# Where two cross-attention layers project their queries, keys and values: first queries inside the first keys' stage, second keys and values in the tail, second scores in row halves

## The chip, the cores and the metric

The kernel is one program on eight cores of a Trainium2 chip. Each core works on one batch row of 256 tokens and never speaks to another core; what they share is read only. The time is that of the slowest core, in microseconds (us), as the device counts it. Before the change it was 1107.61 us, the median of 3 runs (1105.79 to 1111.74).

## The reference

Two layers, each a gated cross-attention followed by a gated feed-forward. Each core has x of 256 tokens by 256 channels; 16 heads of 16 channels.

```python
x = x + tanh(g_xattn[0]) * L0_xattn(layernorm(x), ctx)     # ctx: 8 * 1601 = 12808 keys, all batches
x = x + tanh(g_ffn[0])   * L0_ffn(layernorm(x))            # 8 experts, the best 2 by a softmax router
x = x + tanh(g_xattn[1]) * L1_xattn(layernorm(x), ctx[b])  # only the batch's own 1601 keys
x = x + tanh(g_ffn[1])   * L1_ffn(layernorm(x))            # ternary weights, int8-like rows

# L0_xattn: q, k rounded to 127 steps a head, v a column, the softmax to 255 steps
q = fq(((x @ Wq + bq) * scale)); k, v = fq(split(ctx @ Wkv + bkv))
out = fq_unsigned(softmax(q @ k.T)) @ v @ Wp + bp
# L1_xattn: plain float keys and values
q = qdq(x) @ qdq(wq).T + bq;     k, v = split(ctx_b @ wkv.T + bkv)
out = qdq(softmax(q @ k.T * scale) @ v) @ qdq(wp).T + bp
```

## The kernel before

The program is a row of blocks, written out by hand, with one instruction list for each engine and semaphores between the lists. At the end of a block every engine waits for all the others, so a block lasts as long as its longest list. Nothing is reordered by a scheduler: the order in the code is the order on the engine. In the order of time:

- `first_queries_second_keys`: LayerNorm of x, first queries, and the second layer's keys and values (`wkv1` times `cT1`, fp32). Keys, values and queries go to DRAM scratch (`d_k[1]`, `d_v1`, `d_q[0]`). Its DMA list also starts the loads of the next block.
- `first_keys`: 51 groups (`NG`) of two 126-key tiles. TensorE projects a group from fp16 parts (28 matmuls of 256 columns) and, three groups later, turns the rounded keys (`turn`, 8 transposes); VectorE rounds keys; ScalarE takes values out of PSUM and makes fp16 parts; GpSimd makes the low parts. The order on each engine is a fixed loop with lags. TensorE turns group 0 after it has projected group 3, and projects group 4 only then. ScalarE in round g makes the context parts of group g+4, then takes the values of group g.
- `first_values`: rounds the values; loads keys and queries of the first attention.
- `first_attention`: the largest stage. K and Q lie twice, in two row halves of 51 rows (two copies of the high part, one of the low part, three rows for the maximum), so that two key tiles are multiplied at once. Each head has 26 slots; a "ring" of PSUM banks passes pieces of scores to VectorE for the row maximum.
- `project_experts`: output projection, residual, LayerNorm, router, both experts. Beside it, GpSimd zeroes `K_a1`, `Qm_a1`, `Qe_a1` and spreads the second values into `v1_ones`, and the DMA list brings the second keys back from DRAM.
- `second_queries`: LayerNorm, qdq, projection of the second queries, which go to DRAM and come back in the next block, stacked.
- `second_attention`: as the first, but with full 128-row operands: 13 tiles of 128 keys in 4 slots a head, 7 pieces of scores a head (six of 512 keys, one of 65 for both token tiles), `Qm` for the maxima and `Qe` for the exponents. When the pieces of a head are reduced (`m_found`), GpSimd splits the maximum in three fp16 parts (`split_maximum`), TensorE turns them (`("turn", n, 0)`), VectorE copies them into the query rows, and the head's exponents may start. ScalarE also prepares the ternary weights in the gaps.
- `project_gated_ffn`: the last projection and the gated feed-forward.

## Time and profile before

| what | value |
|---|---|
| median of 3 runs | 1107.61 us |
| the profiled execution | 1105.52 us, span 1103.4 us on its slowest core (core 4) |
| spans of the 8 cores | 1097.5 to 1103.4 us |
| TensorE busy | 934.0 us (85%) |
| VectorE busy | 879.1 us (80%) |
| ScalarE busy | 746.6 us (68%) |
| GpSimd busy | 629.1 us (57%) |

The blocks, by the times at which all engines start anew (core 4): `first_queries_second_keys` 0 to 49.0, `first_keys` to 247.9, `first_values` to 286.7, `first_attention` to 866.2, `project_experts` to 929.0, `second_queries` to 950.5, `second_attention` to 1064.9, `project_gated_ffn` to the end.

```profile
span 1103.4 us, 26282 instructions; the slowest of 8 cores (1097.5 to 1103.4 us)
PE   5599999975559999999999999999998576499954
DVE  2579999979898999999999999999973444388745
ACT  3258888876217888888888888888888321076943
POOL 3366666640117888888888888888889820011100
PEclk9789999986659999999999999999999768599975
```

A digit is the busy share of one of 40 slices of 27.6 us, in tenths; PEclk is the clock granted to TensorE in tenths of full speed. Names: PE is TensorE, PEld its weight loads, DVE VectorE, ACT ScalarE, POOL GpSimd, SP the engine whose queue issues the DMAs. All waits of one block's end look like a wait for a branch (`PEq L...`).

### The profile page before, as it was taken

Reading aid. Unit: us, or ns where it says so; the run is one execution under the profiler, and the core shown is the slowest. Engines: PE = TensorE matmul, PEld = TensorE weight load, DVE = VectorE, ACT = ScalarE, POOL = GpSimd, SP = SyncE. Lnnn points to the kernel's source line nnn. Section 1 sums busy time; section 2 is a strip of 40 time slices with the busy share of each in tenths; the row PEclk is TensorE's granted clock in tenths of the full one; section 3 lists DMA queues with packets and bytes.
Section 4 is the critical chain, followed back from the end, with each engine's and each line's share of the span. In section 5 each row is a group of like instructions: output and inputs, shape, how many; then the busy total and the mean of one; then the engine's idle time right before and its main releaser. Section 6 shows DMA issues by size and latency. Waiting matters only on the chain. (4 is left out here: it accounts for less than half of the span.)

```text
span 1103.4 us, 26282 instructions; the slowest of 8 cores (1097.5 to 1103.4 us)
## 1 busy us (share of the span) xinstructions
PE 934.0 (85%) x10617; PEld 501.9 (45%) x10618; DVE 879.1 (80%) x1173; ACT 746.6 (68%) x1284; POOL 629.1 (57%) x771
## 2 busy tenths in 40 slices
PE   5599999975559999999999999999998576499954
PEld 2479999963213333343333343333333244155522
DVE  2579999979898999999999999999973444388745
ACT  3258888876217888888888888888888321076943
POOL 3366666640117888888888888888889820011100
PEclk9789999986659999999999999999999768599975
DMA  7436767539800333312333213333000593500000
GB/s 206 117 77 132 160 145 149 131 94 133 109 18 2 47 46 47 43 21 31 47 46 47 31 17 46 47 47 46 2 2 2 127 134 84 133 1 2 1 1 10
DMA packets 48734, 71.26 MB, mean 65 GB/s; under 512 B 7740, under 2 KB 43146, under 8 KB 47058
## 3 DMA queue, kind: packets, MB, share of 16 engines
q1 hardware_dynamic: 48614, 69.59, 34.3%
q8 instruction: 84, 1.38, 0.6%
q14 instruction: 36, 0.29, 0.1%
HBM read 52.21 MB, written 17.36 MB: 63 GB/s over the span
## 5 line engine op out<-in xcount | busy, mean ns | idle before, releaser
L1154 ACT ACTIVATE v_raw<-PS 126x512 f32<-126x512 f32 (+1 forms) x832 | 444.9, 587 | 130.0 <-PE PS L1094 92.8
L1185 DVE TENSOR_REDUCE mx_a<-PS 128x1 f32<-128x992 f32 x416 | 482.0, 1188 | 29.5 <-PE PS L1065 24.8
L1046 POOL TENSOR_SCALAR v_raw<-v_raw 126x1024 f16<-126x1024 f32 (+1 forms) x416 | 429.6, 1033 | 90.6 <-ACT v_raw L1154 75.2
L1113 PE MATMUL PS<-v_raw,ones_a 126*32 126x256 f32 x3264 | 263.7, 392 | 1.4 <-POOL v_raw L1046 0.4
L573 PE MATMUL PS<-wkv_parts,ctx_parts 128*128 128x256 f16 (+1 forms) x1224 | 162.2, 275 | 13.6 <-DVEq L633 13.6
L573 PEld LDWEIGHTS PS<-wkv_parts,ctx_parts 128*128 128x128 f16 (+1 forms) x1224 | 118.5, 99 | 29.3 <-issue 14.1
L1116 PE MATMUL PS<-v_raw,v 128*16 128x256 f16 x1632 | 122.4, 275 | 0.0
L1113 PEld LDWEIGHTS PS<-v_raw,ones_a 126*32 126x32 f32 x3264 | 68.4, 108 | 118.2 <-POOL v_raw L1046 82.6
L1094 PE MATMUL PS<-v_raw 51*128 51x256 f16 x1020 | 100.7, 274 | 12.4 <-ACT v_raw L1154 11.9
L1065 PE MATMUL PS<-v_raw 51*128 51x496 f16 x520 | 100.3, 383 | 4.0 <-DVE mx_a L1185 3.9
L619 POOL TENSOR_TENSOR v<-v 126x512 f16<-126x512 f32 x51 | 59.1, 1159 | 71.6 <-ACT v L713 71.6
L1430 DVE TENSOR_REDUCE mx_a<-PS 128x1 f32<-128x512 f32 x96 | 62.8, 687 | 22.5 <-PE PS L1320 22.0
L1397 ACT ACTIVATE e_a<-PS 128x1024 f32<-128x1024 f32 x64 | 55.4, 866 | 32.2 <-PE PS L1346 32.2
L1094 PEld LDWEIGHTS PS<-v_raw 51*128 51x128 f16 x1020 | 30.2, 94 | 94.0 <-ACT v_raw L1154 89.3
L1094 PE MATMUL PS<-v_raw,K_a 51*128 51x256 f16 x612 | 62.0, 280 | 9.2 <-ACT v_raw L1154 7.1
L682 DVE TENSOR_TENSOR v<-k_whole,k_scale 126x512 f32<-126x512 int16 (+2 forms) x52 | 63.5, 1221 | 0.1
L1116 PEld LDWEIGHTS PS<-v_raw,v 128*16 128x16 f16 x1632 | 45.6, 90 | 36.5 <-issue 0.7
L575 PE MATMUL PS<-bkv_parts,bkv_rows 96*128 96x256 bf16 x204 | 56.6, 277 | 0.0
L610 POOL TENSOR_TENSOR ctx_parts<-v,ctx_parts 128x504 f16<-128x504 f32 (+1 forms) x50 | 55.2, 1107 | 0.1
L1320 PE MATMUL PS<-K_a,Qm_a 128*128 128x512 f16 (+1 forms) x128 | 42.0, 366 | 13.6 <-DMA Qm_a<-d_q 12.5
L720 ACT ACTIVATE v<-PS 128x1008 f16<-128x1008 f16 x51 | 51.7, 1016 | 0.6 <-PE PS L558 0.6
L1278 POOL TENSOR_SCALAR ms_a<-ms_a 128x2 f32<-128x2 f32 x16 | 3.1, 193 | 79.7 <-DVE ms_a L1438 76.1
(330 smaller groups left out, 1171.1 us busy)
## 6 DMA issues: line engine op xcount, KB each, us to landing
v<-in_ctxT_dram SPq DMA_DIRECT2D x50, 252.0 KB, 3.6
d_k<-v SPq DMA_DIRECT2D x32, 378.0 KB, 6.4
v_raw<-d_k SPq DMA_DIRECT2D x30, 200.8 KB
v_raw<-d_k SPq DMA_DIRECT2D x30, 199.4 KB
K_a<-d_k SPq DMA_DIRECT2D x18, 200.8 KB
K_a<-d_k SPq DMA_DIRECT2D x18, 199.4 KB
K_a<-d_k SPq DMA_DIRECT2D x3, 800.5 KB
d_k<-k1p SPq DMA_DIRECT2D x2, 800.5 KB
```

Of the source, the lines that this page charges most:

```text
L573: pe.matmul(kv, cp[:, ci, g % RX, c, j * KT:j * KT + rows], Wp[:, wi, c, y * D:(y + 1) * D], start=(c == 0 and x == 0), stop=False)
L575: last = pe.matmul(kv, pick[0:96, 0:rows], bp[0:96, y * D:(y + 1) * D], start=False, stop=True)
L619: g.tensor_tensor(parts[0:KT, i % RP, LO, :, :], kf[0:KT, i % 4, :, :], parts[0:KT, i % RP, HI, :, :], ALU.subtract).then_inc(parts_ready, 1)
L682: over(g, lambda s, n: v.tensor_tensor(by_head(kf[0:n, g % 4, s, :]), by_head(whole[0:n, g % 2, s, :]), along(sk[0:n, g % 2, s, :], 3, HD) ...
L1046: g.tensor_scalar(p[0:KT, k % RE, xs, :], e[0:KT, k % RE, xs, :], 1.0, SHIFT, ALU.mult, ALU.add).then_inc(rounded, 1)
L1065: last = pe.matmul(banks[:, h, 0:CW], queries_of(n)[half(h), t * P:(t + 1) * P], self.K0[n % KEY_SLOTS][half(h), k0:k0 + CW], start=True, ...
L1094: ins = pe.matmul(self.PS[:, (2 * k + h) % E_BANKS, j * T:(j + 1) * T], self.K0[n % KEY_SLOTS][half(h), lt * KT:lt * KT + P], Qe[half(h), ...
L1113: pe.matmul(out(x, 2 * HD), ones[0:r, :], e[0:r, k % RE, x, :], start=(g == 0), stop=False, **where(x))
L1116: last = pe.matmul(out(x, HD), self.v0[:, h * HT + lt, n * HD:(n + 1) * HD], p[:, k % RE, x, :], start=False, stop=(lt == last_of(j)), **w ...
L1154: a.activation(e[0:KT, k % RE, 2 * h:2 * h + js, :].rearrange("p x t -> p (x t)"), self.PS[0:KT, (2 * k + h) % E_BANKS, 0:js * T], ACT.Exp ...
L1185: v.tensor_reduce(mx[:, n % 2, t, c:c + 1], banks[:, :, 0:CW], AX.XY, ALU.max).then_inc(ring_taken, 1)
L1430: v.tensor_reduce(mx[:, n % 2, tiles[0], k0 // BANK:k0 // BANK + 1], bank, AX.X, ALU.max).then_inc(ring_taken, 1)
```

## The change

The block `first_queries_second_keys` is gone.

- First queries: their loads, LayerNorm, projection and rounding now open `first_keys`; TensorE turns them ahead of group 2, VectorE takes them ahead of its round 2. The DMA list waits for that (`qT_taken`), stores the queries, and only then loads context group 5. The gates' loads stand behind the first five context groups; ScalarE waits for them ahead of its first weight parts.
- The raw values lie in two buffers, `v_front` (84 tiles) and `v_back` (18); `v_back` also holds the first queries' temporaries and later the second layer's weights and context.
- `Qm` and `Qe` become one buffer in both attentions.
- Second keys: loaded in `first_attention`, projected in `project_experts` in 8 jobs (per half of the channels: 512, 512, 512 and 65 keys), in between its own work, stored to DRAM and loaded back into two row halves. Second values: projected in `second_queries`, 14 tiles of 115 keys, and never in DRAM.
- `K_a1`'s three rows of ones are now written by GpSimd (`g.memset` on 3 partitions) where 16 DMAs wrote them.
- Second queries are stacked in SBUF (`q_stack`) and turned by TensorE, 32 transposes, instead of going through DRAM.
- Second attention: row halves of 7 tiles of 115 keys, 4 pieces of 2 x 403 keys a head; six operations for the split maximum where there were five. ScalarE keeps the sizes of the ternary weights; their rounding goes to GpSimd.

The diff, cut to what the text below speaks of:

```diff
@@ first_keys
+                sp.dma_start(self.x[:, :, :], w["x"]...).then_inc(ld_x, 16)
+                sp.dma_start(Wq, w["L0_xattn_Wq"]...).then_inc(ld_q, 16)
+                sp.dma_start(bq, on_all_rows(w["L0_xattn_bq"])).then_inc(ld_q, 16)
+                self.load_first_key_inputs(sp)
+                sp.dma_start(raw[:, 0:2], on_all_rows(w["g_xattn"])).then_inc(ld_g, 16)
+                sp.dma_start(raw[:, 2:4], on_all_rows(w["g_ffn"])).then_inc(ld_g, 16)
+                sp.wait_ge(cleared, 5)
+                for i in range(M_PARTS):
+                    sp.dma_start(self.d_ones[i]..., some_ones).then_inc(first_stored, 16)
+                sp.wait_ge(qT_taken, 1)
+                for i in range(2):
+                    for c in range(2):
+                        sp.dma_start(self.d_q[0][i, 8 * c:8 * c + 8]..., q_partsT[:, i, c, :]).then_inc(first_stored, 16)
                 for g in range(NG):
...
+                turn_x()
+                queries()
                 pe.wait_ge(w_low, 1)
...
                 for g in range(NG):
+                    if g == 2:
+                        turn_queries()
                     pe.wait_ge(c_low, g + 1)
...
                 for g in range(NG + 1):
+                    if g == 2:
+                        take_queries()
                     when(g, largest_key)
...
+                a.wait_ge(ld_g, 32)
+                a.activation(self.gates[:, :], raw, ACT.Tanh).then_inc(gates_ready, 1)
                 a.wait_ge(ld_w, 32)
                 a.activation(Wp[:, HI, :, :], W[:, :, :], ACT.Copy).then_inc(w_high, 1)
...
-                a.wait_ge(self.first_stored, 16 * FIRST_STORES)
@@ first_attention
                 self.load_weights(sp)
+                self.load_second_key_inputs(sp)
@@ second_buffers
-    def zero_second_buffers(self, g):
+    def make_second_buffers(self, g):
...
+        for h, n in enumerate(sh.HKEYS1):
+            self.link(g, g.memset(self.K1[h * HALF_ROWS:(h + 1) * HALF_ROWS, :, n:sh.K1WIDE], 0.0), self.gp)
+        g.sem_inc(self.b1_padded, 1)
+        for h, n in enumerate(sh.HKEYS1):
+            at = h * HALF_ROWS + M_AT
+            self.link(g, g.memset(self.K1[at:at + M_PARTS, :, 0:n], 1.0), self.gp)
+        self.link(g, g.memset(self.q_stack[...].bitcast(F32), 0.0), self.gp)
+        g.memset(self.v1_ones[:, :, :, HD:2 * HD], 1.0).then_inc(self.v1_ones_made, 1)
...
+    def load_second_keys(self, sp):
+        for m in range(2):
+            sp.wait_ge(self.k1_low, (m + 1) * len(self.CUTS1))
+            sp.dma_start(self.d_k[1][:, 8 * m:8 * m + 8]..., self.kp1[:, m, :, :]).then_inc(self.k1_stored, 16)
+        sp.wait_ge(self.k1_stored, 16 * 2)
...
+        for h, n in enumerate(sh.HKEYS1):
+            for row, part, _ in STACK:
+                sp.dma_start(self.K1[at:at + HD, :, 0:n], self.d_k[1][part][:, :, k0:k0 + n]...).then_inc(self.k1_loaded, 16)
...
+    def second_keys_on_scalar(self, a, jobs):
+        for j, m, k0, wd in jobs:
+            a.wait_ge(self.k1_ps, j + 1)
+            if j >= 3:
+                a.wait_ge(self.k1_low, j - 2)
+            a.activation(self.kf1[:, j % 3, 0:wd], ...)
+            a.activation(self.kp1[:, m, HI, k0:k0 + wd], ...).then_inc(self.k1_taken, 1)
@@ project_experts
-                self.zero_second_buffers(g)
+                self.make_second_buffers(g)
+                self.second_keys_on_gpsimd(g)
...
+                self.second_keys_on_scalar(a, jobs[0:3])
                 self.norm_root(a, nm)
+                self.second_keys_on_scalar(a, jobs[3:5])
                 a.wait_ge(shifted, 1)
                 a.activation(pr[:, :, :], pr[:, :, :], ACT.Exp).then_inc(exped, 1)
+                self.second_keys_on_scalar(a, jobs[5:8])
@@ second_queries
+                self.second_values_on_tensor(pe, range(0, 9))
                 pe.wait_ge(x_ready, 1)
                 self.turn(pe, xn, self.PS[:, X_T, :], F32).then_inc(x_turned, 1)
                 pe.wait_ge(xT_ready, 1)
                 self.to_tokens(pe, self.PS[:, Q, :], xT, self.wqT).then_inc(q_ready, 1)
-                pe.wait_ge(split, 1)
+                self.second_values_on_tensor(pe, range(9, sh.KT1))
+                pe.wait_ge(high_made, 2)
+                pe.wait_ge(low_made, 1)
@@ second_attention
-        SLOTS, RE = 3, 5
+        SLOTS, RE = 2, 5
...
+            return [(h, j, 2 * g + j) for j in range(2) for h in range(HALVES) if 2 * g + j < HT]
...
-                    if k >= 2:
-                        pe.wait_ge(exp_done, k - 1)
+                    if k >= 1:
+                        pe.wait_ge(exp_done, 2 * k - 1)
```

How the order moves at two places. GpSimd's list in `project_experts`, before and after (`K_a` is the second attention's keys, `v_ones` the values with ones, `k1p`/`k1f` the second keys' parts):

```order
-L1633 MEMSET sixteenths 128x128
-L1529 MEMSET K_a 128x13312
-L1529 MEMSET Qm_a 128x2048
-L1529 MEMSET Qe_a 128x2048
-L1530 MEMSET v_ones 128x208x16
-L1534 COPY v_ones<-v 128x16x16 x12
...
+L1587 MEMSET sixteenths 128x128
+L1419 MEMSET K_a 64x16x13
+L1419 MEMSET K_a 64x16x22
+L1423 MEMSET K_a 3x16x805
+L1423 MEMSET K_a 3x16x796
+L1424 MEMSET q_stack 128x2048
+L1425 MEMSET v_ones 128x224x16
+L1470 TENSOR_TENSOR k1p<-k1f,k1p 128x512 x3
```

One long zeroing has become two, on three partitions each, of 12880 and 12736 elements a partition, and the subtractions that the second keys need stand behind all of them.

ScalarE's list in the same block, from its start to the router's exponential (`probs`):

```order
-L196 ACT_TABLE_LOAD
-L196 ACTIVATE ln_st_m<-ln_st_m 128x2
-L1711 ACT_TABLE_LOAD
-L1711 ACTIVATE probs<-probs 128x16
...
+L1461 ACTIVATE k1f<-PS,v_back 128x512
+L1462 ACTIVATE k1p<-PS,v_back 128x512
+L205 ACT_TABLE_LOAD
+L205 ACTIVATE ln_st_m<-ln_st_m 128x2
+L1461 ACTIVATE k1f<-PS,v_back 128x65
+L1462 ACTIVATE k1p<-PS,v_back 128x65
+L1461 ACTIVATE k1f<-PS,v_back 128x512
+L1462 ACTIVATE k1p<-PS,v_back 128x512
+L1674 ACT_TABLE_LOAD
+L1674 ACTIVATE probs<-probs 128x16
```

Two key jobs and a table load now stand between the LayerNorm's root and the exponential, and each of these two jobs waits for a subtraction on GpSimd.

## Rows read from the trace of the kernel before

**Rows 1.** Busy time by stage (core 4): window, us, engines, PEclk, DMA share, GB/s

```profile
49.00:248.00 199.00, 183.73 (x1836) 163.97 (x1836) 184.09 (x318) 160.71 (x258) 123.67 (x114) 0.95 0.57 126
...
866.00:929.00 63.00, 40.72 (x172) 27.24 (x172) 29.16 (x69) 12.07 (x23) 22.85 (x26) 0.73 0.71 119
```

**Rows 2.** Timeline of the first two blocks: start, us, engine, line, [idle before <-releaser]

```profile
18.06 0.20 ACT L418 ACTIVATE gates<-gates_raw 128x4 f32<-128x4 f32 x1 [4.89 <-DMA gates_raw<-in_g_ffn_dram]
...
48.99 1.06 ACT L732 ACTIVATE wkv_parts<-v 128x1024 f16<-128x1024 f32 x1 [18.14 <-PEq L254]
...
52.58 1.55 POOL L596 TENSOR_TENSOR ctx_parts<-v,ctx_parts 128x504 f16<-128x504 f32 x1
...
57.35 1.44 PE L573 MATMUL PS<-wkv_parts,ctx_parts 128*128 128x256 f16 x6 [13.63 <-DVEq L633]
```

**Rows 3.** TensorE's timeline in the first groups of `first_keys`

```profile
61.79 1.48 PE L573 MATMUL PS<-wkv_parts,ctx_parts 128*128 128x256 f16 x6
...
64.11 0.82 PE L573 MATMUL PS<-wkv_parts,ctx_parts 128*128 128x256 f16 x6
...
72.56 0.60 PE L558 MATMUL PS<-idh,v 126*128 126x126 f16 x8
```

**Rows 4.** The DMA queue's timeline in `second_queries`, four stores of queries

```profile
944.25 1.86 SPq L1837 DMA_DIRECT2D d_q<-q_pT  x4
```

**Rows 5.** DMA issues of the page: KB each, us to landing

```profile
v<-in_ctxT_dram SPq DMA_DIRECT2D x50, 252.0 KB, 3.6
```

**Rows 6.** Timelines of GpSimd, VectorE and ScalarE in `project_experts`

```profile
866.61 11.20 POOL L1529 MEMSET K_a<- 128x13312 f32 x1
...
875.94 1.89 DVE L181 TENSOR_SCALAR ln_st_m<-ln_mv_m 128x2 f32<-128x2 f32 x1
...
878.34 3.26 DVE L189 TENSOR_SCALAR xnm<-x,ln_mv_m,ln_st_m 128x256 f32<-128x256 f32 x2
...
887.95 0.21 ACT L1711 ACTIVATE probs<-probs 128x16 f32<-128x16 f32 x1 [8.50 <-DVE probs L1748]
```

**Rows 7.** Groups by line and shape: busy, mean ns, idle before

```profile
L333 POOL MEMSET some_ones<- 8x1601 f16 x1 | 1.4, 1432 | 0.0
L1185 DVE TENSOR_REDUCE mx_a<-PS 128x1 f32<-128x992 f32 x416 | 482.0, 1188 | 29.5 <-PE PS L1065 24.8
L1154 ACT ACTIVATE v_raw<-PS 126x512 f32<-126x512 f32 x800 | 434.5, 595 | 129.8 <-PE PS L1094 92.8
L682 DVE TENSOR_TENSOR v<-k_whole,k_scale 126x512 f32<-126x512 int16 x50 | 62.6, 1253 | 0.0
L682 DVE TENSOR_TENSOR v<-k_whole,k_scale 126x256 f32<-126x256 int16 x1 | 0.4, 426 | 0.0
```

**Rows 8.** DMA queue: packets, MB, share; 891 to 914, then 952 to 958 us

```profile
q1 hardware_dynamic: 729, 2.15, 100.4%
...
q1 hardware_dynamic: 1355, 0.65, 107.5%
```

**Rows 9.** Groups by line of the first 60 us: busy, mean ns, idle before

```profile
L367 PE MATMUL PS<-wkv,cT 128*128 128x256 f32 (+1 forms) x52 | 13.9, 435 | 0.0
```

**Rows 10.** TensorE's timeline in `second_queries` and at the second attention's start

```profile
934.70 1.11 PE L1556 MATMUL PS<-idf,xn 128*128 128x128 f32 x4 [7.96 <-DVEq L1866]
...
955.99 3.55 PE L1320 MATMUL PS<-K_a,Qm_a 128*128 128x512 f16 x8 [12.51 <-DMA Qm_a<-d_q]
```

**Rows 11.** The maxima's copies of `second_attention`: ns min/median/max, first and last start

```profile
L1421 DVE COPY Qe_a<-PS x16: 283/283/284, 962.7 to 1051.9; 3x256 f16<-3x256 f16 x16
```

**Rows 12.** TensorE's timeline, one slot of `first_attention`

```profile
629.32 0.39 PE L1094 MATMUL PS<-v_raw,K_a 51*128 51x256 f16 x4
...
630.53 0.39 PE L1094 MATMUL PS<-v_raw,K_a 51*128 51x256 f16 x4
```

**Rows 13.** Timelines of VectorE and TensorE, head 0's maximum in `second_attention`

```profile
960.63 0.16 DVE L1438 TENSOR_REDUCE ms_a<-mx_a 128x2 f32<-128x8 f32 x1
...
962.29 0.37 PE L1327 MATMUL PS<-idh,mparts_a 128*128 128x128 f16 x2 [0.81 <-POOL mparts_a L1288]
```

More of the change, by code:

```diff
@@ L1290, in ring_bank, with pair @@
[L1290 to L1299 removed]
+            def pair(i):
+                return self.PS[:, M_BANK + 2 * (i % SLOTS):M_BANK + 2 * (i % SLOTS) + 2, :]
@@ L1312, in ring_place @@
                         pe.wait_ge(ring_taken, i + 1 - SLOTS)
-                    bank = ring_bank(i)
+                    banks = pair(i)
                     if kind == "piece":
-                        tiles, k0, wd = PIECES[j]
-                        if j == 0 and n == 0:
-                            pe.wait_ge(ld_q, 16 * len(STACK))
-                        for x, t in enumerate(tiles):
-                            last = pe.matmul(bank[:, x * wd:(x + 1) * wd], Qm[:, n, t * P:(t + 1) * P],
-                                             self.K1[:, n, k0:k0 + wd], start=True, stop=True)
+                        t, c = divmod(j, CHUNKS)
+                        for h in range(HALVES):
+                            k0 = min(c * CW, sh.HKEYS1[h] - CW)
+                            last = pe.matmul(banks[:, h, 0:CW], Q[half(h), n, t * P:(t + 1) * P],
+                                             self.K1[half(h), n, k0:k0 + CW], start=True, stop=True)
                         last.then_inc(ring_full, 1)
@@ new lines, in second_keys_on_tensor @@
+    def second_keys_on_tensor(self, pe, jobs):
+        for j, m, k0, wd in jobs:
+            if j == 0:
+                pe.wait_ge(self.inputs1_loaded, 16 * 4)
+            if j >= 2:
+                pe.wait_ge(self.k1_taken, j - 1)
+            for c in range(2):
+                ins = pe.matmul(self.PS[:, 7 - j % 2, 0:wd], self.W1kv[:, c, m * P:(m + 1) * P], self.cT1[:, c, k0:k0 + wd],
+                                start=(c == 0), stop=(c == 1))
+            ins.then_inc(self.k1_ps, 1)
@@ new lines, in value_rows, with second_values_on_tensor @@
+    def value_rows(self, t):
+        return min(self.sh.KB, self.sh.LK - t * self.sh.KB)
+    def second_values_on_tensor(self, pe, tiles):
+        for t in tiles:
+            n = self.value_rows(t)
+            if t >= 2:
+                pe.wait_ge(self.v1_taken, t - 1)
+            for c in range(2):
+                ins = pe.matmul(self.PS[0:n, 6 + t % 2, 0:D], self.cT1[:, c, t * self.sh.KB:t * self.sh.KB + n], self.W1kv[:, c, D:2 * D],
+                                start=(c == 0), stop=(c == 1))
+            ins.then_inc(self.v1_ps, 1)
@@ L1807, in second_queries @@
         X_T, Q, Q_T = 0, 1, 2
+        assert [row for row, _, part in STACK if part == HI] == [0, HD]
+        PER_BANK = 2 * BANK // T
+        BATCHES = HEADS // PER_BANK
         self.tern_raw = self.sb(ctx, "tern_raw", [P, len(TERNARY), 2 * F])
@@ L1917, in ternary_on_tensor @@
+            g.tensor_scalar(raw, raw, ROUND + 1.0, ROUND - 1.0, ALU.min, ALU.max).then_inc(self.tern_shifted, 1)
+        else:
+            g.wait_ge(self.tern_shifted, step - 5)
+            g.tensor_scalar(self.tern[i][:, half * F:(half + 1) * F], raw, 1.0, -ROUND, ALU.mult, ALU.add).then_inc(self.tern_made, 1)
     def ternary_on_tensor(self, pe, bank):
```

809 lines of the change are left out of this document (366 added, 443 removed).

## The prediction

> **What bounds the kernel now.** I read the table of busy time by stage first [rows 1]. In `first_keys` TensorE is busy 183.7 of 199 us and VectorE 184.1; from its first matmul, 8.4 us into the block, TensorE has no room left, and a group costs (247.9 − 57.35)/51 groups, with the last turns, about 3.6 us. In `project_experts` TensorE works 40.7 of 63 us, VectorE 29.2, GpSimd 12.1: a chain of dependent steps bounds it, so what delays one step of the chain delays the end. Then the timelines: the first 49 us hold no work that the first group needs except loads and the weights' parts [rows 2]; `second_queries` and the head of `second_attention` wait for queries to come back from DRAM, 12.51 us of TensorE [rows 10]. Last, the pace of `second_attention`: its maxima's copies, 15 intervals from 962.7 to 1051.9, 5.95 us a head [rows 11]. The long first attention (579 us) and `first_values` keep their operations; I count both at 0. Their added loads, 2.3 MB in 579 us, stand behind a queue that moves 33 GB/s there [rows 1]; the single query buffer is refilled between heads of 36 us.
>
> **Start: −33 us.** Before, the first key matmul starts at 57.35 [rows 2]. After, it needs the context's and weights' parts. ScalarE first waits for the gates, which stand last in the queue. Today they land at 18.06 behind 2498 KB of loads (by the shapes in the code); after, behind 2668 KB: about 18.06 × 2668/2498 = 19.2. From ScalarE's first weight part to the end of the first low context part it now takes 52.58 + 1.55 − 48.99 = 5.1 us [rows 2], so the first matmul starts at T0 = 19.3 + 5.1 = 24.4. The queries' chain (LayerNorm, 12 small matmuls, rounding; about 7 us by the same blocks' operations today) starts when x has landed, early in the queue, and is done by 21 to 24, beside this. Bounds 22 (GpSimd's ones for the queries' rows cost nothing) to 28 (they and the queries collide). Gain 57.35 − 24.4 = 33.
>
> **A new wait inside `first_keys`: +10.5 us.** Before, TensorE turns group 0 at 72.56, which is T0 + 15.2 [rows 3]. After, the queries are taken in VectorE's round 2, about T0 + 12.2 + 0.7; the DMA queue waits for that, issues four stores (1.86 us [rows 4]) and only then loads context group 5, which lands 3.6 us later [rows 5] plus about 0.5 of issue: T0 + 19. ScalarE makes context parts of group g+4 ahead of the values of group g, so the values of group 1 wait behind this load. Four half-microsecond takes (595 ns each [rows 7]) and GpSimd's low part (1.2 us by estimate, at most the 1.55 of the first [rows 2]) follow: group 0's turn, queued in TensorE behind projections that need those, comes at T0 + 22.8 instead of T0 + 15.2. What is queued behind the waiting instruction is all of TensorE's list; VectorE has 15 us of room in the whole block and does not catch up for it. That is 7.6 us of idle TensorE. It then resumes at the lower of its two clock levels: six matmuls took 1.48 us at 61.79 and 0.82 at 64.11 [rows 3], and that lower pace lasted from 57.35 to about 63.3. Half of 5.9 us is +3. Sum 10.6, bounds 7 (no half-clock stretch) and 14.
>
> **`project_experts`: +10.5 us.** GpSimd's zeroing today is 11.2 us for 13312 elements a partition on 128 partitions [rows 6], 0.84 ns an element. On 8 partitions, 1601 elements took 1432 ns [rows 7], 0.89 ns an element: fewer partitions are no cheaper. So the two memsets of 3 partitions, 12880 and 12736 elements each, cost 11.5 and 11.4 us. With the pads, the query stack (2 us) and the ones among the values (3 us), GpSimd is through at 867 + 28.5 = 895.3. Two chains now hit this. The first is VectorE's. `tensor_scalar` on 128x2 took 1.89 us starting at 875.94 and ended as the memset ended at 877.8; the two of 128x256 took 3.26 us together, and such a one takes about 0.4 elsewhere [rows 6]. After, the same operation would be held until the memsets of ones are through (about 890.4), the normalized x is ready at 892.4, where today it is at 881.6 [rows 6]: +10.9. The second is ScalarE's: key jobs 3 and 4 wait for GpSimd's subtractions of jobs 0 and 1, first possible at 896.3, and the exponential (at 887.95 today [rows 6]) stands behind both jobs and a table load of 1.3 us: about 899.7, +11.8. The two overlap: the later counts, 11.8. By that rule the first chain stays at +10.9; without it the first chain would be free and the second would still give +11.8. Taken back: TensorE, at 0.73 of its clock in this stage [rows 1], is kept busy by key jobs in between and runs its expert matmuls faster, 1.3 us (0 to 3). Net +10.5, bounds 8 and 14 (16 if the key jobs run at the low level throughout).
> The keys' way out and back: 2.15 MB of keys now need 23 us at 100% of the engines, in 729 packets, 0.5 us of one engine each; of the 512-byte kind 1355 packets were through in 6 us, 0.07 us each [rows 8]. Cost goes by bytes, so 2.46 MB in 1536 shorter rows take 26 us, from about 909.5 to 936, while the block's computation ends near 939.5. 3.5 us of cover; were it per packet, 48 us, the second attention would start at 958: that is the upper bound, +18.
>
> **`second_queries`: −1.5 us.** TensorE's list now opens with 9 of 14 value tiles: 52 such matmuls took 13.9 us [rows 9], 4 a tile, 1.07 each, 9.6 us; the turn of x, which today starts at 5.7 us into the block (934.70 [rows 10]), comes at 9.6. Then the projection, the 5 others (5.4) and 32 transposes with copies (4 us). Block end and start of the scores at about 24.5 to 27 from its start, where today the scores start 27 after it (955.99 − 929.0 [rows 10]). −1.5, bounds −4 and +1.
>
> **`second_attention`: −9.6 us.** Per head, by engine. TensorE: a slot of the row-halved first attention is 630.53 − 629.32 = 1.21 [rows 12]; without that attention's second product for values I take 1.0 × 4, plus 0.9 for the turn and fold: 4.9 at most. VectorE: 1188 ns for 992 elements [rows 7] makes 0.97 for 806, × 4 + 0.9: 4.8. ScalarE: 8 exponentials of 595 ns or less [rows 7], 4.5. So no engine needs more than 4.9. But there is the chain that closes a head: last piece reduced, reduce of maxima at 960.63, five split operations, turn at 962.29: 1.66 us today [rows 13], a sixth adds 0.28. With `SLOTS = 2` the turn would be wanted 2.9 us after the head's slots begin and comes at about 3.5. I take 5.35 a head: (5.95 − 5.35) × 16 = −9.6. Bounds 4.8 (−18) and 6.1 (+2).
>
> **Sum.** −33 + 10.5 + 10.5 − 1.5 − 9.6 = −23.1. The profiled execution took 1105.5, so 1082.4; it was 2.1 under the median, so 1084.5 on the median's footing. A measurement of this kernel can tell about 0.5% (5.5 us) from no change.
>
> **Rivals.**
> - The zeroing costs little (0.15): GpSimd runs three lanes faster than eight, or nothing in the chain meets it. For it: the row on 8 lanes is of 1.4 us only, perhaps all start-up. Against it: 0.84 and 0.89 ns agree at two sizes. `project_experts` +0 to 2: 1084.5 − 9.5 = 1075.
> - The second attention gains nothing (0.17): the maximum's chain, one operation longer with fewer slots ahead of it, sets the pace at 5.95. For it: GpSimd idles between heads and the turn already waits 0.81 us on it [rows 13]. 1084.5 + 9.6 = 1094.
> - The start gains less or the keys come back late (0.11): per-packet cost +18, or T0 at 30 with a longer stall behind the stores: 1101 to 1103.
> - Slower than before (0.05): `first_keys` falls into a slower rhythm. Once delayed by 7.6 us, VectorE's operations meet GpSimd's at another phase. VectorE's scaling of 126x512 keys takes 1253 ns where half its size takes 426, so it is already held once a group, by about 0.4 [rows 7]. Held once more by an operation of GpSimd as long as the low part's 1.55 us [rows 2], VectorE would lose some 1.1 us a group, of which it has 15/51 = 0.3 to spare: 0.8 × 51 = 41 us, 1125. It decides from 0.75 us a group (0.3 of room and 23/51 lost) on. Against: the lags are fixed by semaphores, and the rhythm returns to what binds. The Trainium skill's lock (same page and section) is what would hold it; twice 426 ns against 1253 agrees that it happens.
> - That second keys are not hidden at all: 24 matmuls and stores would have to follow the experts' chain; it is part of the upper bounds above.
>
> **Chances.** Forecast 0.52, the rivals 0.15, 0.17, 0.11, 0.05. The range 1070 to 1099 takes in the first three; the others and some of the tails, 0.2, lie outside. Faster: 0.52 + 0.15 + 0.17 and 0.07 of the fourth, 0.91. Same: 0.04 of the fourth and 0.01 of the fifth, 0.05. Slower: 0.04.
>
> **What would show it.** First key matmul at 24 ± 2; TensorE idle 7 to 8 us once, about T0 + 15, behind context group 5, and a low granted clock after; otherwise 3.5 us a group. Two memsets of 11.5 us on GpSimd in `project_experts`, a VectorE operation ending with them, the exponential 11 to 12 us later in its block, `project_experts` 73 us instead of 63. Keys landed before that block ends. Heads of 5.3 us in `second_attention`. The forecast falls if `first_keys` takes over 3.7 us a group, if the ones are written in under 5 us, or if the heads stay at 5.9.

## The result, and the profile after

The change makes the kernel slightly slower, by under 1%. The ratio to the kernel before is 1.0065, 95% interval 1.0038 to 1.0093, which is about 7 us; the medians are 1118.83 us against 1107.21 in the same session. The ratio leaves out executions in which one die was disturbed and the medians do not, so differences below are taken from ratios. The forecast was 1084, with a range of 1070 to 1099: the time lies outside it, on the other side of no change.

The page of the kernel after, its head, the busy tenths and the granted clock; the columns are as in the page of before.

```profile
span 1112.5 us, 26418 instructions; the slowest of 8 cores (1097.3 to 1112.5 us)
PE   3799999755599999999999999999984786899854
PEclk8899999865599999999999999999998698655956
```

The clock's line is where they differ: slices 35 to 38, the second attention, read `6559` where the kernel before has `5999`. By core:

```profile
core 0: 1112.5 us, clock 0.886
core 4: 1097.3 us, clock 0.905
```

The cores are 15 us apart; before they were 6 apart. The same stages as [rows 1], slowest core (core 0), in the view of stretches (window, us, then busy time of PE, PEld, DVE, ACT, POOL, then PEclk, DMA share, GB/s):

```profile
0.00:22.80 22.80, 4.84 (x12) 3.27 (x13) 11.70 (x22) 6.49 (x10) 9.40 (x28) 0.85 0.50 123
22.80:220.90 198.10, 184.36 (x1844) 164.56 (x1844) 181.30 (x318) 152.37 (x252) 114.29 (x102) 0.96 0.43 126
...
839.30:915.10 75.80, 52.37 (x205) 32.59 (x205) 41.79 (x70) 20.59 (x39) 34.70 (x23) 0.82 0.51 97
915.10:939.80 24.70, 18.67 (x100) 14.68 (x101) 12.55 (x21) 9.43 (x20) 12.09 (x14) 0.93 0.55 186
939.80:1074.90 135.10, 115.47 (x902) 47.29 (x902) 77.07 (x132) 72.85 (x157) 37.87 (x116) 0.66 0.00 1
```

| stretch | before, core 4 | after, core 0 | difference | forecast |
|---|---|---|---|---|
| to the first key matmul | 57.35 | 22.8 | −34.5 | −33 |
| rest of `first_keys` | 190.6 | 198.1 | +7.5 | +10.5 |
| `first_values`, `first_attention` | 618.3 | 618.4 | +0.1 | 0 |
| `project_experts` | 62.8 | 75.8 | +13.0 | +10.5 |
| `second_queries`, to the first score | 27.0 | 24.7 | −2.3 | −1.5 |
| `second_attention` from there | 108.9 | 135.1 | +26.2 | −9.6 |
| `project_gated_ffn` | 38.5 | 37.6 | −0.9 | 0 |
| sum | | | +9.1 | −23.1 |

One row carries the miss. Its inside is read from the starts of the maxima's copies, one a head, as in [rows 11], in the view of one tile (durations, first and last start):

```profile
L1293 DVE COPY Q_a<-PS x16: 282/283/284, 946.4 to 1058.6; 3x256 f16<-3x256 f16 x16
```

Fifteen heads take 112.2 us where before they took 89.2. Their lengths on core 0, head 1 to head 15, each the time from the copy of the head before to its own: 5.92 6.92 5.82 8.65 8.95 8.94 8.95 11.61 8.69 8.94 5.71 5.82 5.81 5.81 5.71. There are two lengths, and the clock is the difference:

```profile
960.00:968.00 8.00, 5.93 (x72) 2.75 (x74) 6.73 (x11) 6.33 (x16) 1.19 (x6) 1.00 0.01 2
968.00:1030.00 62.00, 58.81 (x388) 23.20 (x380) 31.80 (x56) 30.04 (x66) 16.90 (x50) 0.50 0.00 1
1030.00:1060.00 30.00, 24.70 (x279) 11.48 (x278) 23.16 (x41) 21.52 (x50) 15.95 (x40) 1.00 0.01 2
```

```profile
964.34 1.06 ACT L1893 ACTIVATE tern_size<-tern_raw 128x1024 f32<-128x1024 f32 x1
...
965.29 0.20 ACT L1893 ACTIVATION_READ_ACCUMULATOR tern_size<-tern_raw 128x1 f32 x1
...
966.03 0.28 PE L1223 MATMUL PS<-Q_a,K_a 51*128 51x256 f16 x2 [0.77 <-ACT e_a L1272]
...
967.16 0.40 PE L1223 MATMUL PS<-Q_a,K_a 51*128 51x256 f16 x4 [0.67 <-ACT e_a L1272]
```

By slices of 1 us TensorE was busy 0.26, 0.45 and 0.84 from 965 on; from 968.2 the clock is 0.50. The Trainium skill ("TensorE: Matmul & The Clock Gate", "A second HAM failure mode: psum-queue depth-cycling") describes a like pattern in another kernel: an engine that idles a little between groups of matmuls, a clock that goes down and up, and throughput lost to it. The trace agrees with the going down; here the clock then stays down for 62 us at 95% busy.

All eight cores fall at this place. On cores 2 to 5 the clock is back after three heads, until head 8; they have five slow heads in all, the other four cores seven or eight. On core 4, the fastest, the stage takes 124.7 us: 10.4 of the 15 us between it and core 0.

### The profile page after: what moved, and what is told of

The parts are those of the page before. It is cut to its first block and busy times, and to the rows that moved or that the text cites. A ratio compares the mean times of both kernels' runs of the same rounds, so it can differ in the third digit from the quotient of the medians.

```text
span 1112.5 us, 26418 instructions; the slowest of 8 cores (1097.3 to 1112.5 us)
## 1 busy us (share of the span) xinstructions
PE 947.4 (85%) x10693; PEld 497.5 (45%) x10694; DVE 889.5 (80%) x1129; ACT 746.1 (67%) x1353; POOL 662.1 (60%) x805
## 5 line engine op out<-in xcount | busy, mean ns | idle before, releaser
L1052 ACT ACTIVATE v_front<-PS 126x512 f32<-126x512 f32 (+1 forms) x832 | 444.9, 587 | 130.3 <-PE PS L992 92.9
L1081 DVE TENSOR_REDUCE mx_a<-PS 128x1 f32<-128x992 f32 x416 | 482.0, 1188 | 29.2 <-PE PS L963 24.4
L944 POOL TENSOR_SCALAR v_front<-v_front 126x1024 f16<-126x1024 f32 (+1 forms) x416 | 428.3, 1030 | 91.2 <-ACT v_front L1052 75.7
L1011 PE MATMUL PS<-v_front,ones_a 126*32 126x256 f32 x3264 | 263.5, 391 | 1.2 <-POOL v_front L944 0.3
L1014 PE MATMUL PS<-v_front,v 128*16 128x256 f16 x1632 | 122.4, 275 | 0.0
L1011 PEld LDWEIGHTS PS<-v_front,ones_a 126*32 126x32 f32 x3264 | 68.4, 108 | 117.8 <-POOL v_front L944 82.3
L992 PE MATMUL PS<-v_front 51*128 51x256 f16 x1020 | 100.8, 275 | 12.2 <-ACT v_front L1052 11.9
L963 PE MATMUL PS<-v_front 51*128 51x496 f16 x520 | 100.3, 383 | 4.0 <-DVE mx_a L1081 3.9
L1272 ACT ACTIVATE e_a<-PS 115x512 f32<-115x512 f32 (+1 forms) x128 | 63.0, 548 | 56.1 <-PE PS L1223 56.1
L963 PE MATMUL PS<-K_a,v_front 51*128 51x496 f16 x312 | 63.8, 407 | 14.7 <-DVE mx_a L1081 12.5
L992 PE MATMUL PS<-v_front,K_a 51*128 51x256 f16 x612 | 62.0, 281 | 9.2 <-ACT v_front L1052 7.1
```

Source lines behind the costliest of these rows:

```text
L944: g.tensor_scalar(p[0:KT, k % RE, xs, :], e[0:KT, k % RE, xs, :], 1.0, SHIFT, ALU.mult, ALU.add).then_inc(rounded, 1)
L963: last = pe.matmul(banks[:, h, 0:CW], Q[half(h), n, t * P:(t + 1) * P], self.K0[n % KEY_SLOTS][half(h), k0:k0 + CW], start=True, stop=True)
L992: ins = pe.matmul(self.PS[:, (2 * k + h) % E_BANKS, j * T:(j + 1) * T], self.K0[n % KEY_SLOTS][half(h), lt * KT:lt * KT + P], Q[half(h), n ...
L1011: pe.matmul(out(x, 2 * HD), ones[0:r, :], e[0:r, k % RE, x, :], start=(g == 0), stop=False, **where(x))
L1014: last = pe.matmul(out(x, HD), self.v0[:, h * HT + lt, n * HD:(n + 1) * HD], p[:, k % RE, x, :], start=False, stop=(lt == last_of(j)), **w ...
L1052: a.activation(e[0:KT, k % RE, 2 * h:2 * h + js, :].rearrange("p x t -> p (x t)"), self.PS[0:KT, (2 * k + h) % E_BANKS, 0:js * T], ACT.Exp ...
```

## Experiments

**Was it the pauses?** `e1_small_sizes` shortens ScalarE's operation. The ternary scales are not the reference's in it.

```diff
-        at = slice(half * F, (half + 1) * F)
+        at = slice(half * F, half * F + 8)
```

> The changed kernel, with each of ScalarE's six sizes of ternary weights (heads 0 to 5 of the second attention) taken over 8 columns instead of 1024, so the ternary scales are not the reference's; everything else unchanged. In the changed kernel these 1.26 us (1.06 and 0.20) delay an exponential, TensorE idles 0.76 and 0.67 us behind it in head 3, its granted clock falls from 1.00 to 0.50 and stays there for three to seven heads of 8.95 us instead of 5.8. Theory A (those pauses drop the clock, and the low clock is the whole loss): the clock, once up in head 2 or so, stays up; no head of 8.95 us follows; the last core's second attention takes about 105 to 110 us instead of 135, the kernel 1087 to 1093 us. Theory B (row halves themselves do not keep the clock up, with or without the sizes): heads of 8.95 us remain, time 1108 or more. Theory C (a head is slow for another reason, two slots instead of three): heads stay near 8.9 us even at a full clock.

Measured: ratio 1.0053 (1.0024 to 1.0082), not clear of the changed kernel's 1.0065. But the clock stayed up where it fell before: on all eight cores heads 3 to 7 took 5.81 to 5.83 us each. Then came another pause, in front of head 8's turn, and from that head on seven of the cores had five slow heads (9.5 us with the pause, then 8.7 to 9.0), the eighth core eight. TensorE's timeline, and the stretches (columns as above):

```profile
993.74 0.37 PE L1202 MATMUL PS<-idh,mparts_a 128*128 128x128 f16 x2 [2.86 <-POOL mparts_a L820]
```

```profile
960.00:990.00 30.00, 25.63 (x296) 12.39 (x290) 24.24 (x43) 21.46 (x55) 5.58 (x29) 1.00 0.01 2
990.00:1030.00 40.00, 35.98 (x240) 13.46 (x234) 20.56 (x35) 17.62 (x40) 18.63 (x42) 0.53 0.00 1
```

GpSimd's first rounding step had been put ahead of that head's split and waited there for the scales. So there are two causes of a pause, and removing one was not enough. Theory A had the right place, but neither its 105 to 110 us for the stage nor its 1087 to 1093 for the kernel came.

`e2_fill` adds work for TensorE instead, in one of the two pauses.

```diff
+                        if ring[i - 1][0] == "turn" and i > NM + SLOTS + 1:
+                            for x in range(12):
+                                pe.matmul(pair(i - 1)[:, 1, 0:P], self.idh[:, :], self.idh[:, :], start=True, stop=True)
```

> The changed kernel with added work for TensorE alone: in each head of the second attention, behind the piece that follows the turn, 12 more products of 128 columns (identity by identity) into a PSUM bank that nobody reads, about 0.65 us at the full clock and 1.3 us at the low one. They fill one of the two pauses of a head. Theory A (pauses drop the clock): the clock stays up where it fell before, and added work makes the kernel faster, by up to 25 us, or, if the one remaining pause is enough to drop it, slower by 1.3 us for each head at the low clock. Theory B (the shapes of the operands, not the pauses): the clock falls as before, low heads take 10.3 instead of 8.95 us, time up by 5 to 10 us against the changed kernel. Theory C: heads above 8 us at a full clock.

Ratio 1.0082 (1.0054 to 1.0110), so no gain for the kernel. But from 960 to 990 us the clock is 1.00 on core 0, and on all eight cores heads 4 to 7 take 6.33 to 6.34 us, with ScalarE's sizes in them, where core 0 of the changed kernel was at 0.50 and 8.95. At the second cause the clock falls again, to heads of 10.2 us. The operands are still those of row halves, and more work for TensorE kept the clock: that rules theory B out.

The first cause is not a certain one. Two runs shown further down, `e4_ones_whole` and `e6_queue_order`, leave the second attention as it is in the changed kernel. On core 4 of the first and core 0 of the second TensorE has the same two pauses of 0.77 and 0.67 us head after head, and the clock stays up to head 7 (heads of 6.33 us) all the same. Core 0 of `e6_queue_order`:

```profile
950.00:975.00 25.00, 19.22 (x224) 8.73 (x221) 19.52 (x33) 19.90 (x44) 4.78 (x24) 1.00 0.01 2
```

What decides whether such a pair drops the clock, none of the runs shows. The pause of 2.9 us before head 8's turn was followed by the low clock on all eight cores of e1, and on these two.

**Both causes away.** `e5_early_sizes` keeps all work and moves it: four sizes before the first exponential, two in heads 0 and 1, the rounding a head after the scales.

```diff
-        SIZES_AT = 6
-        TERNARY_AT = [n * NSL + 1 for n in range(SIZES_AT)]
+        SIZES_AT = 2
+        TERNARY_AT = [1, NSL + 1]
...
-                    if n > SIZES_AT:
+                    if n > SIZES_AT + 1:
...
+                for step in range(4):
+                    self.ternary_on_scalar(a, step)
```

> The changed kernel with both causes of a pause in the second attention taken away and all work kept: ScalarE takes four of the six sizes before the first exponential, where it idles 5 us, and two in heads 0 and 1; their sums are gathered at head 3, and GpSimd's rounding steps begin a head after the scales are there, so that they no longer hold up a split. After the run with small sizes (clock up in heads 2 to 7, then a pause of 2.7 us before head 9, where GpSimd waited for the scales, and the clock down for four to seven heads of 8.95 us): theory A (pauses of TensorE drop the clock, nothing else) says that once up the clock stays up to the end, heads 3 to 15 all take 5.7 to 5.8 us, the second attention 100 to 104 us on every core instead of 122 to 135, the kernel 1085 to 1092. Theory B (the clock also falls without a pause, after so many heads): heads of 8.95 us again somewhere, 1100 or more.

Ratio 0.9817 (0.9780 to 0.9853), 27.5 us less than the changed kernel and within theory A's 1085 to 1092; but the stage takes 108.5 us on core 0, not its 100 to 104. On every core heads 4 to 15 run at the full clock, in 5.71 to 5.82 us but for one of 6.46 and one of 6.09 to 6.10. Stretch and tile of its core 0:

```profile
960.00:1047.90 87.90, 72.83 (x810) 34.64 (x810) 61.37 (x109) 58.04 (x130) 34.37 (x96) 0.98 0.01 2
```

```profile
L1295 DVE COPY Q_a<-PS x16: 283/283/284, 945.9 to 1035.1; 3x256 f16<-3x256 f16 x16
```

Here TensorE is busy 83%, less than the 95% at which the low clock stayed (the same work fills more of the time at the low clock). And the fifteen heads take 89.2 us, what they took before [rows 11]. A settled head is shorter, 5.82 us where before it was 5.95 to 6.03 on the core of [rows 11], but the first six take 37.0 us where they took 35.6. So even with the clock kept the row halves gain nothing in the sum.

**The ones.** `e4_ones_whole`:

```diff
-            self.link(g, g.memset(self.K1[at:at + M_PARTS, :, 0:n], 1.0), self.gp)
+        ones = struct.unpack("<f", struct.pack("<ee", 1.0, 1.0))[0]
+        self.link(g, g.memset(self.K1[:, :, :].rearrange("p h n -> p (h n)").bitcast(F32), ones), self.gp)
```

> The changed kernel, its two memsets of ones on 3 partitions (12880 and 12736 fp16 elements each, 21.6 us together) replaced by one memset of the whole second key buffer, 6544 fp32 words a partition, each two fp16 ones; the pads are zeroed after it, the keys overwrite the rest. Theory A (a memset costs by elements a partition, and what it costs is the delay of project_experts): one memset of about 5.5 us, the router's exponential about 11 us earlier in its block, project_experts 63 to 65 us instead of 74 to 76, the kernel 9 to 12 us faster than the changed one, if the second attention's clock falls in the same way. Theory B (the block is late because of the second keys' own work on ScalarE and TensorE): under 4 us gained.

Ratio 0.9943 (0.9910 to 0.9976), 13.5 us less than the changed kernel. GpSimd in the changed kernel and in this one:

```profile
840.54 21.61 POOL L1423 MEMSET K_a<- 3x12880 f16 x2 [0.15 <-POOL K_a L1419]
```

```profile
838.27 5.56 POOL L1419 MEMSET K_a<- 128x6544 f32 x1
```

128 partitions instead of 3, and a quarter of the elements a partition: a quarter of the time. `project_experts` fell from 75.8 to 57.7 us on core 0, below the 62.8 of before, more than theory A's 63 to 65. Where the 5 us below come from is seen in the block cut at the start of the router's exponential, first in the kernel before (core 4), then in this run (core 0):

```profile
866.20:887.95 21.75, 9.23 (x32) 7.14 (x32) 11.40 (x18) 2.77 (x3) 18.22 (x13) 0.56 0.86 224
887.95:929.00 41.05, 31.50 (x140) 20.10 (x140) 17.75 (x51) 9.30 (x20) 4.63 (x13) 0.82 0.64 64
...
837.90:857.26 19.36, 14.42 (x53) 8.74 (x54) 9.55 (x18) 8.37 (x14) 16.32 (x19) 0.94 0.76 209
857.26:895.60 38.34, 33.02 (x152) 20.64 (x150) 17.95 (x51) 12.14 (x26) 2.43 (x3) 0.94 0.66 87
```

2.4 us lie ahead of the exponential and 2.7 behind it, where the granted clock is 0.94 instead of 0.82.

**The queue.** `e6_queue_order` puts the stores of queries (behind their wait for `qT_taken`) from ahead of the loop to `if g == 4:` in it, behind group 9's load.

> The changed kernel with the four stores of the first queries moved in the DMA queue's list from ahead of context group 5 to behind context group 9; nothing else. Theory A (group 5's load, queued behind a store that waits for VectorE, makes the stall in first_keys): no idle of TensorE over 2 us there, the block ends 7 to 10 us earlier, the kernel's time about 7 us less than the changed one's, if the second attention's clock falls alike. Theory B (the stall is made by VectorE's round with the queries, or by the turn waiting for them): under 2 us.

Ratio 1.0015 (0.9983 to 1.0047), some 5.5 us less; the two intervals overlap, so the kernel's time alone does not show a gain. The trace of the block does. In the changed kernel ScalarE waited for group 5's load, and TensorE's turn of group 0 came like this, at the low clock afterwards (1.48 us for six matmuls):

```profile
40.56 0.62 ACT L636 ACTIVATE ctx_parts<-v 128x504 f16<-128x504 f32 x1 [11.78 <-DMA v<-in_ctxT_dram]
...
43.96 1.02 PE L405 MATMUL PS<-idh,v 126*128 126x126 f16 x8 [6.63 <-POOL v L486]
44.77 1.48 PE L427 MATMUL PS<-wkv_parts,ctx_parts 128*128 128x256 f16 x6
```

With the other order the first key matmul starts at 21.15 us on core 0, and the block's part from there takes 190.55 us instead of 198.1, 7.5 us less and as long as before the change (190.55):

```profile
21.15:211.70 190.55, 183.11 (x1844) 163.84 (x1844) 181.95 (x318) 151.87 (x252) 113.25 (x101) 0.97 0.53 130
```

TensorE's waits for the rounded keys in `first_keys` (us in total, times, longest), changed kernel and this run:

```profile
PE PS L405 <- POOL v L486: 9.5, 3, 6.6
...
PE PS L406 <- POOL v L487: 3.3, 2, 2.2
```

**Together.** `e7_three_repairs` has the edits of e4, e5 and e6.

> The changed kernel with three repairs at once: the ones by one memset of whole words, the query stores behind context group 9, and the early sizes with the later rounding. Theory A (the three costs are separate and add): from the changed kernel's 1117 us, 16 for the ones, 7 for the queue and 25 to 30 for the clock: 1062 to 1070 us. Theory B (one repair gives way to the next wait, such as the second keys' way back from DRAM, which the ones covered): under two thirds of the sum, 1078 or more.

Ratio 0.9639 (0.9592 to 0.9686), median 1069.46 us: faster than both kernels, 4.3% or 47 us under the changed one. The three alone gave 13.5, 27.5 and 5.5, together 46.5: they add, as theory A says. Stages of its core 0: `project_experts` 59.3, `second_queries` 26.1, `second_attention` 108.6.

**What sets a head at the full clock.** I had priced it at 5.35 us by the chain of the maximum. Two runs give that chain more room: `e3_turn_late` (on the changed kernel, `TURN` 3 for 2: the turn a slot later) and `e8_repairs_ahead` (on the three repairs, `AHEAD` `NM` for `NM - 1`: scores one piece further ahead).

> The changed kernel with one number changed: the turned maxima of the next head stand in the last slot of a head (TURN 3) instead of the third, so one more piece of scores stands between a head's last reduction and the turn. At a full clock a head now takes 5.71 to 5.82 us with VectorE at about 5 us of work and waiting 0.5 us for the turn. Theory A: the pause in front of the turn shrinks, heads at the full clock take 5.1 to 5.5 us, but the exponentials of the next head wait for the maxima instead, and the clock may still fall at the sizes; time 1095 to 1110. Theory B (the turn is on the path of the exponentials): heads of 6 us or more, and time 1112 or more.

> The three repairs, and scores one piece further ahead in the second attention (AHEAD 4 instead of 3). At a full clock a head takes 5.8 us by a circle: maxima copied 0.6, three pieces reduced 2.8, the last reduce and its signals 0.3, six split operations 1.55, TensorE's turn 0.5. With one piece more ahead only two reductions stand in that circle. Theory A (the circle sets 5.8): heads of 4.9 to 5.2 us at the full clock, 8 to 12 us less than with the repairs alone. Theory B (TensorE's own work, about 5 us, and the exponentials' waits set it): 5.6 us or more, or the clock falls again in the new pauses and the kernel is slower than with the repairs alone.

Ratios 1.0199 (1.0175 to 1.0224) and 0.9866 (0.9819 to 0.9913), both worse than what they were made from. At the full clock a head took 5.87 and 5.81 to 5.82 us: more room for the chain of the maximum did not shorten a head, so that chain is not what sets 5.8. What they did change was the clock: in e8 cores 1, 6 and 7 fell back to heads of 8.95 us, in e3 core 7 ran at 0.54 for 120 us.

`e9_gather_late` tries the circle between TensorE's scores and ScalarE's exponentials.

```diff
-                    if g == LAG and n >= 1:
+                    if g == LAG + 1 and n >= 1:
```

> The three repairs, and ScalarE's gather of the previous head (0.39 us, of which 0.27 in sequence) moved in the second attention from behind the exponentials of slot 2 to behind those of slot 3. Neither a later turn (5.87 us a head) nor scores further ahead (5.82) changed the 5.82 us that a head takes at the full clock, so the circle is another. Theory A: TensorE's scores of slot 2, then in series on ScalarE their exponentials (1.08), the gather (0.27) and slot 3's (0.54), then TensorE's scores of the next slot 0 and its 3.55 us of work up to slot 2: 3.55 + 0.38 + 1.89 = 5.82. Taking the gather out gives 5.55 us a head, 3 to 4 us for the kernel against the three repairs alone. Theory B (VectorE's reductions set the pace): no change in the heads.

Ratio 0.9713 (0.9670 to 0.9757). Its profile had a granted clock of 0.81 on cores 0 to 3 throughout the second attention and 1.00 on cores 4 to 7, so I read the latter: 5.70 to 5.73 us a settled head, neither theory A's 5.55 nor theory B's unchanged 5.82. Moving 0.27 us out of the supposed circle gave 0.1, and the kernel was not faster than with the three repairs (0.9639). So the gather has some part in the 5.82; that a circle of TensorE and ScalarE sets it is argued, not shown.

**How much does a pause cost?** Memsets on GpSimd ahead of head 9's split, in the repairs and in the kernel before.

```diff
+                    if n == 9:
+                        for _ in range(12):
+                            self.link(g, g.memset(pause[:, :], 0.0), self.gp)
```

> The three repairs, and on GpSimd twelve memsets of 128x128 (some 3 us) ahead of the split of head 9's maximum; nothing else does more work. Theory A (one pause of TensorE at the full clock drops it, and a head of row halves at the low clock, with TensorE busy 96% and a small wait in each head, does not get it back for several heads): head 8 or 9 is 2.5 to 3.5 us longer, the clock falls to 0.50 in it, then two to six heads of 8.95 us, so a pause of 3 us costs 10 to 20 us. Theory B (a pause costs its own length): 3 us, the clock back at once.

> The kernel before, with the same twelve memsets on GpSimd ahead of the split of head 9's maximum. Its heads of 128-row operands take 5.95 us with TensorE busy 96%. Theory A (it is the pause, whatever the shapes): the clock falls here too and the kernel becomes 5 to 20 us slower than before. Theory B (only the changed kernel's heads, with TensorE at 85% at the full clock, lose it): about 3 us, the clock back within one head.

The repairs: ratio 0.9806 (0.9772 to 0.9839), 18 us more than without the memsets of 3.1 us. The kernel before: 1.0005 (0.9983 to 1.0026), nothing. But the pauses of TensorE were not the same, 2.98 us in the first and 0.98 in the second:

```profile
974.34 0.37 PE L1207 MATMUL PS<-idh,mparts_a 128*128 128x128 f16 x2 [2.98 <-POOL mparts_a L821]
```

```profile
1015.66 0.27 PE L1332 MATMUL PS<-idh,mparts_a 128*128 128x128 f16 x2 [0.98 <-POOL mparts_a L1289]
```

So two more runs: 21 memsets in the kernel before, 4 in the repairs.

> The kernel before, with 21 memsets (5.3 us) instead of 12 ahead of the split of head 9's maximum. With 12, TensorE paused 0.98 us only (its order covers some 2 us), against 2.98 us in the three repairs with the same memsets, so the two were no equal test. 21 should make its pause 3.2 to 3.4 us. Theory A (a pause of 3 us drops the clock whatever the shapes of the operands): the clock falls to 0.50 here too; its heads at the low clock then take 9 us or more, and the kernel becomes 8 to 30 us slower than before. Theory B (the shapes matter: 128-row operands keep the clock): 4 us slower, no stretch at 0.50.

> The three repairs with 4 memsets (1.0 us) instead of 12 ahead of the split of head 9. TensorE's pause before that turn becomes about 0.9 us, as long as the one that cost the kernel before nothing but its length. Theory A (pauses count by length alone): clock stays up, about 1 us slower than the three repairs. Theory B (the row-halved heads already idle 15% at the full clock, in two pauses of 0.3 and 0.6 us, so that one more of 0.9 us is enough): the clock falls on some cores or all, 5 to 20 us slower than the repairs alone. The changed kernel's own fall behind pauses of 0.76 and 0.67 us speaks for B.

`e12`: ratio 1.0047 (1.0029 to 1.0065), 5 us. The pause was 3.31 us, and now the clock fell in the kernel before too, as in theory A, but was back within a head, at the price of theory B: head 9 took 9.9 to 10.0 us, head 10 6.8 to 8.3 instead of the 5.7 of e11, the next ones 6.03 as ever. Its core 0, in stretches, and last a stretch of core 6:

```profile
1010.00:1015.00 5.00, 4.82 (x29) 2.32 (x30) 2.62 (x6) 1.41 (x2) 1.01 (x6) 0.50 0.00 0
1015.00:1020.00 5.00, 4.75 (x33) 2.69 (x33) 3.41 (x7) 3.39 (x5) 0.00 (x0) 0.90 0.00 0
1020.00:1025.00 5.00, 4.98 (x51) 2.83 (x50) 3.74 (x9) 4.63 (x6) 0.97 (x5) 1.00 0.01 3
...
1025.00:1030.00 5.00, 5.00 (x30) 2.49 (x28) 2.76 (x7) 1.41 (x2) 0.97 (x5) 0.50 0.00 0
```

In the repaired kernel a pause of 2.98 us was followed by one to six heads of 8.6 to 8.95 us, by core. `e13`: ratio 0.9680 (0.9638 to 0.9721), an interval that overlaps e7's; the pause was 0.89 us on core 4, head 9 took 6.75 us on every core, and on seven of them no slow head followed or preceded it. Core 5 had lost it three heads earlier, with no memset there (8.81 8.94 8.94), and had it back by then; core 2 of e10 likewise at head 3. So the repaired order too stands near the edge. A single pause of under 1 us added 0.9 us to its head in either kernel (6.75 against 5.82 us here, 7.55 against 6.61 in e11); one of 3 us drops the clock in either; what differs is the way back. Why it differs is open. The row-halved heads at the low clock have a small wait in each (TensorE 58.81 of 62 us busy), where those of before had 5.00 of 5.00 on core 6; but core 0 rose again from 4.82 of 5.00, 96%, about the same share as the 95% that stayed down. No run took the wait away.

## Why the prediction was wrong, point by point

- *Start, −33*: right, −34.5. The gates' operation started at 17.79 (forecast 19.2), the first key matmul at 22.80 (24.4).
- *The new wait in `first_keys`, +10.5*: right in mechanism, too dear: +7.5. Group 5's context was there 17.8 us behind the first key matmul (forecast 19), TensorE idled 6.63 us, not 7.6, and was at the low clock for 2.5 us behind it, not 5.9. e6 shows the cause: with the stores moved the 7.5 us are gone.
- *`project_experts`, +10.5*: right in mechanism. Memsets of 21.6 us (22.9), VectorE's normalization held to 864.19, past them and the query stack's memset behind them (24.9 us into the block where before it was 15.4), the exponential 32.95 us into its block against 21.75, +11.2 (11.8). What I took back for a warmer TensorE, 1.3, was not there: the part behind the exponential became 1.8 longer. e4 shows that the memsets of ones were all of it, and 5 us more: 2.4 ahead of the exponential, where in the kernel before the one long memset had held VectorE, and 2.7 behind it at the higher clock, which is the warmer TensorE that I had counted with. The rows of the changed kernel, core 0:

```profile
847.21 4.20 DVE L190 TENSOR_SCALAR ln_st_m<-ln_mv_m 128x2 f32<-128x2 f32 x1
...
851.93 12.26 DVE L198 TENSOR_SCALAR xnm<-x,ln_mv_m,ln_st_m 128x256 f32<-128x256 f32 x2
...
870.33 0.38 DVE L1712 TENSOR_TENSOR probs<-probs,mst 128x16 f32<-128x16 f32 x1
...
870.95 1.28 ACT L1674 ACT_TABLE_LOAD   x1
872.25 0.21 ACT L1674 ACTIVATE probs<-probs 128x16 f32<-128x16 f32 x1
```

  Of the two chains the second ended last, as forecast: VectorE had the exponential's input at 870.7, ScalarE came at 872.25, behind the key jobs and the table load. One reading of [rows 1] was wrong: the 12.1 us given to GpSimd are ScalarE's, GpSimd had 22.9; no term used it.
- *Keys by way of DRAM, 0*: right; the first score matmul started with its block.
- *`second_queries`, −1.5*: right, −2.3.
- *`second_attention`, −9.6*: the step that failed, by 35.8 us. 9.2 are a mis-sized term: with the clock kept, the stage takes 108.5 us (e5), 0.4 less than before and not 9.6. I had 5.35 us a head; a settled one measured 5.82. What sets 5.82 stays open: the chain of the maximum does not (e3, e8), and moving ScalarE's gather gave 0.1 (e9). The other 26.6, 135.1 less 108.5, are pauses and the clock behind them, which my sum did not have. Every duration in that part was one at the full clock. My numbers had TensorE at 4.9 of 5.35 us a head, and I read the rest as room. The state it gave up is in the kernel before, core 4, during the heads of [rows 11]:

```profile
962.00:1052.00 90.00, 86.44 (x766) 46.58 (x766) 69.77 (x150) 68.69 (x94) 14.86 (x76) 0.97 0.01 1
```

  The clock's price stood in my text for `first_keys` (+3), and nowhere for the stage with the shortest groups and the most waits.
- *Rivals*: "the second attention gains nothing" is what the stage does without the loss of clock. That it fits is luck: its reason, that the chain of the maximum sets the pace, is what e3 and e8 speak against. The slower side was placed in `first_keys`, where apart from the one wait the pace of a group stayed as it was (190.55 us for 51 groups in e6 and before), and no rival had a clock that falls and stays. ScalarE's sizes and GpSimd's rounding of the ternary weights had no term in my sum at all. ScalarE's work of a head is 4.2 us (e1: 21.46 of 30 us in heads of 5.82), and a size adds 1.26 in six of them: 5.4, already above my 5.35. Where the sizes and the rounding stood cost 27.5 us (e5).

## What to carry to other kernels

Where a change takes work from TensorE, or makes its groups shorter, price every duration at both levels of its clock, and look for the longest pause that each list can cause, not for the mean busy share: six operations of 1.3 us on ScalarE and the rounding steps on GpSimd, engines with room on average, cost 27 us here by where they stood. An operation that only has to be done sometime belongs where its engine already waits and TensorE is at the low clock anyway, not ahead of a step on which TensorE depends. Price a GpSimd memset by its elements a partition, write it in the widest type that fits, and add what VectorE can't do meanwhile.

## What the runs showed of the hardware

- The granted clock stayed at 0.50 for 62 us with TensorE busy 95%, and stayed up elsewhere with TensorE 83% busy (e5) or 77% (e6, core 0): the busy share does not tell on which level it is.
- Single pauses of 0.88 to 0.98 us of TensorE left the clock up (e11, e13); single pauses of 2.86 to 3.31 us were followed by the low clock (e1, e10, e12). Pairs of 0.77 and 0.67 us stood ahead of the fall in the changed kernel, and did not drop the clock on two cores of e4 and e6.
- A GpSimd memset on 3 partitions of 12880 fp16 elements took 10.85 us, one on 128 partitions of 6544 fp32 words 5.56: 0.84 and 0.85 ns an element, against 0.84 in [rows 6] and 0.89 in [rows 7].
- During the memsets on 3 partitions VectorE's `TENSOR_SCALAR` on 128x2 elements took 4.20 us and two on 128x256 took 12.26. The first ended at 851.41, the memset beside it at 851.39; the second of the pair, 1.97 us long, ended at 864.19, the query stack's memset at 864.05. The Trainium skill ("SBUF — State Buffer", "SBUF: two separate sides") has the shared port pair locked for whole instructions; the trace agrees, also for a memset on three partitions.
- Not every VectorE operation is held: beside the same memset `TENSOR_TENSOR` on 128x512 from PSUM took 0.69 us, `BATCH_NORM_STATS2` 0.75 for two and `RECIPROCAL` on 128x2 0.17, the times that they take in e7 with GpSimd idle (1029 to 1037 us).
